# Layer 3 of a graph kernel: a later step on ScalarE and VectorE, and half-wise products for groups of edges that meet two tiles

### Which function is being tuned?

```python
def _gcn_layer(x, W, b, src, dst, n_nodes):        # layers 1 and 2, each followed by relu
    h = x @ W
    deg = segment_sum(ones, dst) + SELF_LOOP_W
    dinv = rsqrt(deg)
    agg = segment_sum(h[src] * (dinv[src] * dinv[dst])[:, None], dst)
    return agg + h * (SELF_LOOP_W * dinv * dinv)[:, None] + b

x = layernorm(x + relu(layer2(relu(layer1(x)))))

x_l = x @ W_l.T + b_l                              # layer 3
agg = segment_sum(x_l[src], dst)
deg = segment_sum(ones, dst)
x = layernorm(x + agg / maximum(deg, 1)[:, None] + x @ W_r.T)
```

### What does the change do?

In layer 3 ScalarE and VectorE do a tile's step three groups past the tile's end instead of two; TensorE keeps two in all layers. In layer 3 a doubled group is multiplied by halves: where its first half (chunks 0 and 1) holds the crossing, the old tile gets only that half and the new tile all four chunks; otherwise the old tile gets all four chunks and the new tile only the second half. For this the setup finds the range of tiles of each half of a group, and a flag for each group travels to TensorE with the table of ranges. A copy of the destinations moves from VectorE to ScalarE. The diff, cut to its core:

```diff
-LAG = 2
+LAG = (2, 2, 3)
+RING = 4
 PE_LAG = 2
...
-    NUMBERS = 3 * GROUPS + 1
+    NUMBERS = 4 * GROUPS + 1
...
 # ScalarE, setup
+            act.wait_ge(edges_loaded, 16)
+            act.activation(dst_rel[:, :], dst_c, ACT.Copy).then_inc(targets_made, 1)
...
 # ScalarE, in each group (VectorE alike)
-                            done = act.snap(before[s % LAG], min_val=0, max_val=LAST)
+                            done = act.snap(before[(s - LAG[layer]) % RING], min_val=0, max_val=LAST)
...
-                            act.reg_mov(before[s % LAG], hi_of(act, i * SLOTS + s, r))
+                            act.reg_mov(before[s % RING], hi_of(act, i * SLOTS + s, r))
...
 # VectorE, setup
-            link(dve.tensor_reduce(group_range[0:GROWS, 0, :], dst_g[0:GROWS], AX.X, ALU.min))
-            link(dve.tensor_reduce(group_range[0:GROWS, 1, :], dst_g[0:GROWS], AX.X, ALU.max))
-            dve.tensor_scalar(range_i[0:GROWS], group_range[0:GROWS], 7, None, ALU.arith_shift_right)\
+            dst_halves = dst_g[0:GROWS].rearrange("p a (h e) -> p (a h) e", h=2)
+            link(dve.tensor_reduce(half_range[:, 0, :], dst_halves, AX.X, ALU.min))
+            link(dve.tensor_reduce(half_range[:, 1, :], dst_halves, AX.X, ALU.max))
+            link(dve.tensor_scalar(half_tile_i, half_range, 7, None, ALU.arith_shift_right))
+            link(dve.tensor_copy(half_tile.rearrange("p m a h -> p m (a h)"), half_tile_i))
+            link(dve.tensor_reduce(group_notes[:, 0, :], half_tile[:, 0], AX.X, ALU.min))
+            link(dve.tensor_reduce(group_notes[:, 1, :], half_tile[:, 1], AX.X, ALU.max))
+            lowest = group_notes[:, 0, :]
+            link(dve.tensor_tensor(group_notes[:, 2, :], half_tile[:, 1, :, 0], lowest, ALU.is_gt))
+            link(dve.tensor_tensor(begins_over[:, :, 0], half_tile[:, 0, :, 1], lowest, ALU.is_gt))
+            dve.tensor_tensor(group_notes[:, 3, :], group_notes[:, 2, :], begins_over[:, :, 0], ALU.subtract)\
                .then_inc(raw_made, 1)
-            dve.tensor_copy(dst_rel[:, :], dst_c)
...
 # TensorE, in each group; add_new waits for the new tile's bank and its matrices, as before
+                            if layer < 2:
+                                add_old(range(CHUNKS - 1))
+                                with pe.If(hi > lo):
+                                    add_old(range(CHUNKS - 1, CHUNKS))
+                                    close(lo)
+                                    add_new(range(CHUNKS))
+                                with pe.Else():
+                                    add_old(range(CHUNKS - 1, CHUNKS)).then_inc(split_free, 1)
+                            else:
+                                with pe.If(hi > lo):
+                                    add_old(range(CHUNKS // 2 - 1))
+                                    crosses = pe.value_load(ranges[0:1, bass.ds(3 * GROUPS + i * SLOTS + s, 1)], min_val=0,
+                                                            max_val=1)
+                                    with pe.If(crosses > 0):
+                                        add_old(range(CHUNKS // 2 - 1, CHUNKS // 2), closes=True).then_inc(agg_done[layer], 1)
+                                        add_new(range(CHUNKS))
+                                    with pe.Else():
+                                        add_old(range(CHUNKS // 2 - 1, CHUNKS), closes=True).then_inc(agg_done[layer], 1)
+                                        add_new(range(CHUNKS // 2, CHUNKS))
+                                with pe.Else():
+                                    add_old(range(CHUNKS)).then_inc(split_free, 1)
```

More of the change, by code:

```diff
@@ L53, in gnn_program @@
     table = [nc.dram_tensor(f"table{n}", (ROWS, D), fp32, kind="Internal").ap() for n in range(3)]
-    raw_dram = nc.dram_tensor("raw_ranges", (2, GROUPS), i32, kind="Internal").ap()
+    raw_dram = nc.dram_tensor("raw_ranges", (4, GROUPS), fp32, kind="Internal").ap()
     range_dram = nc.dram_tensor("ranges_dram", (1, NUMBERS), i32, kind="Internal").ap()
@@ L133, in gnn_program, with small @@
         assert at[0] <= FIRST
-        raw_i = notes[:, 0:2 * GROUPS].bitcast(i32)
-        raw_f = notes[:, 2 * GROUPS:4 * GROUPS]
+        raw_f = notes[:, 0:4 * GROUPS]
         assert NUMBERS <= 2 * D
-        group_range = pair[:, 0, 0:2 * HALVES].bitcast(i32).rearrange("p (m a) -> p m a", m=2)
-        range_i = pair[:, 1, 0:2 * HALVES].bitcast(i32).rearrange("p (m a) -> p m a", m=2)
+        pair_flat = pair[:, :, :].rearrange("p a f -> p (a f)")
+        WIDE = HALVES * 2
+        def small(at, width):
+            return pair_flat[0:GROWS, at * WIDE:at * WIDE + width]
+        half_range = small(0, 2 * WIDE).bitcast(i32).rearrange("p (m a) -> p m a", m=2)
+        half_tile_i = small(2, 2 * WIDE).bitcast(i32).rearrange("p (m a) -> p m a", m=2)
+        half_tile = small(4, 2 * WIDE).rearrange("p (m a h) -> p m a h", m=2, h=2)
+        group_notes = small(6, 4 * HALVES).rearrange("p (m a) -> p m a", m=4)
+        begins_over = small(8, HALVES).rearrange("p (a o) -> p a o", o=1)
         masked_f = notes[:, 4 * GROUPS:4 * GROUPS + NUMBERS]
-        masked_i = pair[:, :, :].rearrange("p a f -> p (a f)")[0:1, 0:NUMBERS].bitcast(i32)
+        masked_i = pair_flat[0:1, 0:NUMBERS].bitcast(i32)
         steps_f = bias[0:1, 0:GROUPS]
@@ L171, in gnn_program @@
         digits_made = sem("digits_made")
+        targets_made = sem("targets_made")
         node_hot_made = sem("node_hot_made")
@@ L300, in _ @@
             sp.wait_ge(raw_made, 1)
-            sp.dma_start(raw_dram.rearrange("m (a p) -> p m a", p=GROWS), range_i[0:GROWS],
+            sp.dma_start(raw_dram.rearrange("m (a p) -> p m a", p=GROWS), group_notes,
                          allow_slow_non_contiguous=True).then_inc(raw_stored, 16)
             sp.wait_ge(raw_stored, 16)
-            sp.dma_start(raw_i, raw_dram.rearrange("m (o g) -> o (m g)", o=1)).then_inc(raw_loaded, 16)
+            sp.dma_start(raw_f, raw_dram.rearrange("m (o g) -> o (m g)", o=1)).then_inc(raw_loaded, 16)
             sp.wait_ge(masked_made, 1)
@@ L525, in _ @@
                 base = act.snap(passes * (layer * BODIES * SLOTS))
-                before = [act.alloc_register(f"act_before{layer}_{s}") for s in range(LAG)]
-                for s in range(LAG):
+                before = [act.alloc_register(f"act_before{layer}_{s}") for s in range(RING)]
+                for s in range(RING):
                     act.reg_mov(before[s], 0)
@@ L644, in _ @@
             dve.wait_ge(raw_loaded, 16)
-            link(dve.tensor_copy(raw_f, raw_i))
             lo_f, hi_f = raw_f[:, 0:GROUPS], raw_f[:, GROUPS:2 * GROUPS]
+            crosses_f, mixed_f = raw_f[:, 2 * GROUPS:3 * GROUPS], raw_f[:, 3 * GROUPS:4 * GROUPS]
             link(dve.tensor_tensor(steps_f, hi_f, lo_f, ALU.subtract))
@@ L655, in _ @@
             link(dve.tensor_tensor(worst, worst, worst2, ALU.max))
-            reach = LAG + 1
+            reach = PE_LAG + 1
             link(dve.tensor_tensor(steps_f[:, 0:GROUPS - reach], hi_f[:, reach:GROUPS], hi_f[:, 0:GROUPS - reach],
@@ L664, in _ @@
             link(dve.tensor_tensor(worst, worst, lo_f[:, 0:1], ALU.max))
+            link(dve.tensor_reduce(worst2, mixed_f, AX.X, ALU.max))
+            link(dve.tensor_tensor(worst, worst, worst2, ALU.max))
             link(dve.tensor_scalar(keep, worst, 1.0, None, ALU.is_lt))
-            link(dve.tensor_scalar(masked_f[:, 0:2 * GROUPS], raw_f, keep, None, ALU.mult))
+            link(dve.tensor_scalar(masked_f[:, 0:2 * GROUPS], raw_f[:, 0:2 * GROUPS], keep, None, ALU.mult))
             link(dve.scalar_tensor_tensor(out=masked_f[:, 2 * GROUPS:3 * GROUPS], in0=masked_f[:, GROUPS:2 * GROUPS],
                                           scalar=3.0, in1=masked_f[:, 0:GROUPS], op0=ALU.mult, op1=ALU.subtract))
-            link(dve.tensor_scalar(masked_f[:, 3 * GROUPS:NUMBERS], keep, -float(TILES - 1), float(TILES),
+            link(dve.tensor_scalar(masked_f[:, 3 * GROUPS:4 * GROUPS], crosses_f, keep, None, ALU.mult))
+            link(dve.tensor_scalar(masked_f[:, 4 * GROUPS:NUMBERS], keep, -float(TILES - 1), float(TILES),
                                    ALU.mult, ALU.add))
@@ L682, in _ @@
                .then_inc(bias_pair_made, 1)
+            dve.wait_ge(targets_made, 1)
             dve.wait_ge(lo_loaded, 32)
@@ L785, in _ @@
                 dve.reg_mov(seen, 0)
-                before = [dve.alloc_register(f"dve_before{layer}_{s}") for s in range(LAG)]
-                for s in range(LAG):
+                before = [dve.alloc_register(f"dve_before{layer}_{s}") for s in range(RING)]
+                for s in range(RING):
                     dve.reg_mov(before[s], 0)
@@ L822, in _ @@
                                 continue
-                            done = dve.snap(before[s % LAG], min_val=0, max_val=LAST)
+                            done = dve.snap(before[(s - LAG[layer]) % RING], min_val=0, max_val=LAST)
```

(19 more changed lines are left out.)

### What did one profiled run look like?

One profiled execution on the slowest core, in us unless ns is written; L12 is line 12 of the kernel. 1 busy time (PEld: TensorE's weight loads), 2 busy tenths in 40 slices (PEclk: granted clock), 3 DMA queues, 4 the chain that ended last, 5 costly groups with the idle time before them and its releaser, 6 DMA issues.

```text
span 3344.2 us, 83518 instructions
## 1 busy us (share of the span) xinstructions
PE 3090.4 (92%) x9628; PEld 1661.7 (50%) x9629; DVE 1780.0 (53%) x5065; ACT 1635.2 (49%) x2464; POOL 2339.9 (70%) x2469
## 2 busy tenths in 40 slices
PE   8399999999999969999999999978999999999999
PEld 7244444444444434454445445534555555555554
DVE  8644444444444435555555555544555555555554
ACT  0045554555555534555555555544555555555554
POOL 0277777777777757777777777757777777777772
PEclk9999999999999989999999999999999999999999
DMA  4777777787878767888888888867787777777773
GB/s 164 271 233 239 239 240 239 239 240 237 241 234 244 236 184 237 254 258 255 250 254 252 254 254 253 254 200 222 233 239 240 235 239 231 237 232 233 234 228 118
DMA packets 284595, 783.90 MB, mean 234 GB/s; under 512 B 62377, under 2 KB 62546, under 8 KB 283752
## 3 DMA queue, kind: packets, MB, share of 16 engines
q0 software_dynamic: 196560, 644.25, 64.5%
q10 hardware_dynamic: 55824, 102.78, 8.9%
q1 hardware_dynamic: 31368, 29.86, 2.9%
HBM read 725.30 MB, written 51.38 MB: 232 GB/s over the span
## 4 chain that ended last, share of the span: by engine, by line
PE 44%; POOL 31%; issue 15%; DMA 3%; DVE 2%; ACTq 1%; ACT 1%; DVEq 1%; POOLq 1%; PEldq 0%
POOL rows L391 30%; PE agg_ps L969 18%; PE prod_ps L904 7%; PE agg_ps L965 5%; PE agg_ps L966 5%; PE prod_ps L912 5%; DMA rows<-table,src_body 3%; PE turn_ps L872 2%; PE turn_ps L924 1%; PE agg_ps L936 1%; ACT part_hi L545 1%; PE turn_ps L928 1%; DMA table<-rows 1%; POOL tail L391 0%; ACTq L238 0%
## 5 line engine op out<-in xcount | busy, mean ns | idle before, releaser
L391 POOL DMA_INDIRECT rows<-table,src_body x2418 | 2295.9, 950 | 936.3 <-issue 903.4
L542 ACT ACTIVATE hi_ps<-rows 128x512 fp32r<-128x512 f32 x1248 | 708.4, 593 | 1218.1 <-DMA rows<-table,src_body 853.4
L969 PE MATMUL agg_ps<-rows,whole_hot 128*128 128x512 f32 x2340 | 1122.9, 600 | 0.0
L805 DVE TENSOR_TENSOR part_lo<-rows,hi_ps 128x512 fp32r<-128x512 f32 x1248 | 799.8, 680 | 583.1 <-ACT hi_ps L542 581.4
L965 PE MATMUL agg_ps<-part_hi,onehot 128*128 128x512 f32 x1248 | 647.7, 519 | 180.6 <-ACT part_hi L545 154.1
L545 ACT ACTIVATE part_hi<-rows 128x1024 fp32r<-128x1024 f32 x624 | 649.6, 1041 | 0.0
L799 DVE TENSOR_SCALAR onehot<-window,dst_rel 128x128 fp32r<-128x128 bf16 x1248 | 322.5, 309 | 589.0 <-issue 483.9
L969 PEld LDWEIGHTS agg_ps<-rows,whole_hot 128*128 128x128 f32 x2340 | 447.2, 191 | 323.9 <-issue 268.9
L966 PE MATMUL agg_ps<-part_lo,onehot 128*128 128x512 f32 x1248 | 494.0, 396 | 0.0
L965 PEld LDWEIGHTS agg_ps<-part_hi,onehot 128*128 128x128 f32 x1248 | 236.5, 190 | 426.6 <-issue 398.4
L799 DVE TENSOR_SCALAR whole_hot<-window,dst_rel 128x128 f32<-128x128 bf16 x1248 | 315.8, 304 | 0.0
(11 more groups left out here) (126 smaller groups left out, 1898.0 us busy)
## 6 DMA issues: line engine op xcount, KB each, us to landing
tail<-table SPq DMA_DIRECT2D x4992, 2.0 KB
rows<-table,src_body POOLq DMA_INDIRECT x2418
mine<-table ACTq DMA_DIRECT2D x98, 256.0 KB
table<-z ACTq DMA_DIRECT2D x98, 256.0 KB
pair<-x_rows ACTq DMA_DIRECT2D x49, 256.0 KB
pair<-table ACTq DMA_DIRECT2D x49, 256.0 KB
y_rows<-z ACTq DMA_DIRECT2D x49, 256.0 KB
rows<-x_rows SPq DMA_DIRECT2D x3, 2048.0 KB, 19.5
```

The lines of the kernel that those rows point to most:

```text
L391: pool.indirect_dma_start(place, None, table[layer], bass.IndirectOffsetOnAxis(ap=src_body[:, b, s, c:c + 1], axis=0))\
L542: act.activation(hi_ps[:, (s * PAIRED + c) % HI_BANKS, :], rows[:, s, c * D:(c + 1) * D], ACT.Copy).then_inc(hi_ps_made, 1)
L805: dve.tensor_tensor(part_lo[:, s % SPLIT, c * D:(c + 1) * D], rows[:, s, c * D:(c + 1) * D], hi_ps[:, (s * PAIRED + c) % HI_BANKS, :], ALU ...
L969: last = pe.matmul(to, hot, from_rows, start=False, stop=closes and c == CHUNKS - 1)
```

### How fast was the old version?

| what | value |
|---|---|
| median of 3 runs (lowest, highest) | 3344.7 us (3344.6, 3350.82) |
| the profiled execution's own time | 3345.99 us |
| its span in the profile | 3344.2 us |
| TensorE matmuls (PE), share of the span | 92% |
| GpSimd (POOL) / VectorE (DVE) / ScalarE (ACT) | 70% / 53% / 49% |
| gathers of GpSimd in all three layers | 2418, mean 950 ns, 0.30 us between two of them |
| chain of work that ended last: PE / POOL / issue | 44% / 31% / 15% |
| granted TensorE clock, mean | 0.988 of full speed |
| PE busy, from 2400 to 3200 us | 200.0, 198.9, 199.0 and 200.0 us of each 200 us |

### What happened to the run time?

Run time stayed within half a per cent, up by 0.32%.

The changed kernel takes 3355.71 us (median of 7 runs, 3350.39 to 3358.79) against 3344.7 us before: a ratio of 1.0032, with a 95% interval of 1.0022 to 1.0042. It is slower by about 11 us, where 47 us less were forecast. The profiled execution took 3354.52 us, its span is 3352.7 us.

The account below looks back on a forecast made before the run. TensorE and GpSimd's gathers were taken to limit each other in layer 3. Last gather at about 3254 us, then some 6, 2.64 and 21.6 us, gave about 3285; 10 to 15 us for disturbance gave 3298 us, between 3284 and 3322.

Parts of the forecast that it names:

- A doubled group loses 1.72 or 0.92 us of TensorE's work: Layer 3, TensorE's products: mean 1.32 us less for each of some 47 doubled groups, 62 us, all on the path.
- The added value load on TensorE: Layer 3, TensorE: the added load, taken together with the setup operations on VectorE, is hidden, within 2 us.
- The few setup operations: Setup on VectorE: the added operations, taken together with TensorE's added value load, are hidden, within 2 us.
- Gathers that are never held back: Layer 3, GpSimd: without some 35 us of holding back, last gather starts 34 us earlier, about 3254; end about 3285 us.
- The later step's strongest danger: Layer 3, TensorE's turn: waiting costs 2.64 us in 48 steps, 127 us, end 3410; slower by over 0.2%: chance 0.05.

### Why was the prediction wrong?

The main cause of the 11 us lost where 47 were to be won: TensorE's time in layer 3 was taken as the time of its products, but its instruction stream (for each group of 512 edges two numbers loaded into registers, branches, register operations and waits, one after the other) ran only just ahead of them. A plain group, whose edges lie in one tile, takes the stream at least 3.21 us and its products 2.65 us. The stream makes this up in two places, where the products are long: at the tile's step (7.7 us of products with the weights and of turning) and, before the change, at the doubled group, whose edges lie in two tiles (5.29 us of products, 3.72 us of stream at the quickest). The halves cut the doubled group's products to some 3.98 us, 61 us in all, and the change made its stream longer by a load and a branch, 4.69 us at the quickest. So TensorE paused, for 35.2 us ahead of 52 groups in 800 us, each time with the data ready for at least 7.5 us.

A busy share of 100% does not show how little slack the stream had, but the trace of before does, in the records of the stream. These are the two loads of each group (2400 to 3200 us; line, queue of TensorE's stream, operation, count: shortest, median and longest ns, first and last start):

```profile
L235 PEldq TENSOR_LOAD <-ranges x157: 297/304/789, 2401.5 to 3196.0; - x157
L238 PEldq TENSOR_LOAD <-ranges x157: 295/303/1003, 2402.4 to 3196.9; - x157
```

Before the change a plain group's first matmul started 2.24 us (median) after the stream had reached it and never over 2.63 us, and of all 157 groups of that stretch 22 started within 0.15 us. After the change the median is 0.35 us, and 75 of 155 groups start within 0.15 us.

The runs show both halves of this. Halving the products alone, with the old step, gave 3349.95 us against 3346.17, a loss of 0.13%; loading one number a group in place of two (first tile, last tile and flag packed into one), with the products as before, gave 3342.78 against 3347.0, a gain of 0.11%; both together gave 3311.16 against 3347.0, a gain of 1.05%. With two numbers loaded a group and none in the middle, the halves brought nothing: 3350.41 with them against 3350.9 without, both with the later step of ScalarE and VectorE. Two limits of nearly equal length hide each other's removal.

The same in groups, worked out from the starts of the groups' first matmuls in TensorE's timeline of layer 3 (means, groups 20 to 204, us). The sum is that of a tile with four groups; 208 groups in 49 tiles make 4.24 a tile.

| | doubled group | the next | the one with the step | the one after | sum |
|---|---|---|---|---|---|
| before | 5.22 | 2.70 | 10.67 | 2.37 | 20.96 |
| the change | 4.69 | 3.59 | 10.42 | 2.39 | 21.09 |
| the change, its flag inside the last tile's number | 4.37 | 3.66 | 10.42 | 2.45 | 20.89 |
| one number, halves, later step | 4.03 | 2.72 | 11.21 | 2.33 | 20.29 |
| one number, products as before | 5.29 | 2.65 | 10.71 | 2.33 | 20.98 |

Point by point:

- *A doubled group loses 1.72 or 0.92 us of TensorE's work, 62 us in all, all of it on the path.* Right as to the products: the records that disappeared are worth 61 us. Wrong as to the path, and this is the step that failed: TensorE was held by its instruction stream as soon as its products got shorter. A doubled group and the one behind it took 8.28 us together, where they had taken 7.92 us, and with the flag's own load taken out still 8.02 us. With one number loaded a group, doubled groups that cross in their first half take 3.69 us and those that cross in their second 4.36, against 3.57 and 4.37 of products (two groups of 2.645 us less 1.72 or 0.92).
- *The added value load on TensorE is hidden, within 2 us.* This failed too, and is the smaller part. The doubled group took 4.69 us where its products would have taken some 3.98, and the group behind it 3.59 in place of 2.65: 1.65 us lost where 1.3 were won. The flag's load is only part of that: carried inside a number that is loaded anyway it gave back 7 us (ratio 1.0010 against 1.0032), about 0.15 us a load. Taking out another 208 loads gave 35 us more, 0.17 us a load, before the gathers became the limit. The few setup operations did stay within the 2 us: layer 3's first gather starts 0.35 us later. The prediction asked what the new load costs, and not how much slack the stream had before it.
- *Gathers that are never held back let the last one start at 3254 us, and the kernel end at 3285 us.* Too early by 15 us. The gathers had been held back by 19 us before the change, and not by 35. The 2418 gathers counted are those into the ring of eight buffers; those into the buffer `tail`, 13 a layer, are not in that row. Layer 3 has 819 (the instructions of GpSimd that both traces show from 2245 us on), so the last can start at 2246.27 + 818 x 1.25 = 3268.8 us at best, and the same sum, with its 30 us after that, ends at about 3299 us: the predicted 3298 was the best case. With one number loaded a group and the later step the last gather starts at 3274.69 us, and 38 us later all is done, where 56 us followed the last gather before. So even the best case lies nearer 3307 us.
- *The later step's strongest danger: TensorE's turn waits for ScalarE's split of a third group, 48 times.* The mechanism was right and the count wrong. With the later step alone it happened once to any effect, near the start of layer 3, where TensorE has no backlog: a wait of 2.20 us and a group of 14.58 us in place of 10.70. That kernel took 3350.9 us against 3346.17 (+0.13%, interval 0.04 to 0.23%). Elsewhere TensorE is far behind: from 2400 to 3200 us a group's split is ready at least 4.5 us ahead of its first matmul. With one number a group and the halves, where TensorE has caught up, the wait did come back, 16 times in 800 us and for 15.0 us in all.

So the loss of 0.32% has two parts. The later step alone costs 0.13%, the one wait near the start of layer 3. The halves alone cost 0.13% as well: the stream that the added load and branch make longer takes back a little more than the products gave. Together they measured 0.06% more than the sum of the two, which is within the intervals.

How the stream's time divides can be read from the same records. In the quickest plain group before the change (3.21 us) the two loads take 0.59 us, three branches 0.61 and nine register operations 0.86; the wait on a semaphore and two checks of a loaded number take 0.09, and 1.05 us lie between the 17 records, about 0.06 us each time. The Trainium skill, "DMA: Bandwidth & Descriptors" (section "Latency and other measured facts"), gives about 600 ns as the floor of a `tensor_load`. The trace does not agree: what it records as TENSOR_LOAD takes 0.30 us here in the median and 0.295 at the shortest. The Trainium skill, "Advanced Engine Details and Errata" (section "Control Flow Timing"), gives 108 ns for a compare-and-branch; those of the stream took 0.07 to 0.21 us in that stretch before the change, most of them 0.20. The 0.15 to 0.17 us a load above are what came off the end of the kernel, and not what a load takes. Which part of the stream would be cheapest to remove is not shown: no run takes out a branch or a wait by itself, and the runs with fewer loads also have some more register arithmetic.

### What carries over to other kernels?

A TensorE that is busy all the time can still be limited twice, by its matmuls and by the register loads and branches of its own program; before taking matmuls away, count what each loop step loads and decides, read in the trace how long these instructions take and how far they run ahead of the matmuls, and pack the numbers that steer a step into one. When two limits are nearly equal, removing either alone shows nothing or a loss, and only the pair, tried in a table of two by two, shows the gain. Count the gathers of every buffer before putting a floor under a transfer-bound stage.

### What did the hardware show that was not expected?

After the pause of TensorE near the start of layer 3 the granted clock fell. In the kernel with the later step alone TensorE was busy for 3.03 of the 5.00 us ahead of the step; then a stretch had a granted clock of 0.70, a mix of the 1.2 and the 2.4 GHz level, and eight records took 5.39 us that otherwise take 3.60:

```profile
2308.00:2313.00 5.00, 3.03 (x9) 1.46 (x8) 2.20 (x6) 3.02 (x6) 3.78 (x5) 1.00 0.74 213
2313.00:2318.60 5.60, 5.38 (x9) 2.36 (x10) 2.78 (x9) 2.72 (x5) 4.08 (x6) 0.70 0.78 258
```

So of the 3.9 us that this step lost some 2.2 are the wait, and 1.8 the slower records right behind it. The kernel before has a dip too, some 10 us earlier, behind a pause of 2.99 us in which TensorE waits for gathered rows to be split. The kernel with the later step has that one as well (0.50 from 2295 to 2300 us), and the dip above is a second one. In the kernel before:

```profile
2300.00:2308.00 8.00, 8.00 (x19) 4.14 (x18) 3.13 (x9) 4.76 (x8) 6.08 (x7) 0.77 0.78 236
```
